# Expert tiles with plain float32 weights as the stationary operand, and a combine by diagonal matrices

## What was changed

The eight routed experts' first weights stay in float32, in `w13_all`; only the two shared experts' are split. For each tile VectorE copies its expert's weights, 128x512, to one of four buffers (`stage`), two tiles ahead. They are the stationary operand in four 128x128 pieces, the transposed rows move, and the product comes out transposed, so that it isn't split and not transposed again. Four PSUM banks serve the first products in place of two. Expert numbers are read for 24 tiles at a time, by TensorE and by VectorE. The loop over turns is written out. GpSimd's tiny instruction ahead of each indirect DMA is gone. The combine makes 64 diagonal matrices of the tokens' weights (VectorE for four blocks, ScalarE for four); TensorE multiplies them with the two results and adds these in PSUM, VectorE applies the gain and adds x. Seven products that nothing reads stand on TensorE between the tiles and the combine.

```diff
-AHEAD, BEHIND_T, BEHIND_D = 2, 2, 3
+AHEAD, BEHIND = 2, 2
+LOAD = 2
+DIAG_LATE, KEEP = 4, 7
...
-        w13_hi = sb("w13_hi", [P, NFF, NC * 2 * P], F32R)
-        w13_lo = sb("w13_lo", [P, NFF, NC * 2 * P], F32R)
+        w13_hi = sb("w13_hi", [P, NSH, NC * 2 * P], F32R)
+        w13_lo = sb("w13_lo", [P, NSH, NC * 2 * P], F32R)
+        w13_all = sb("w13_all", [P, NEXP, NC * 2 * P])
...
+        t_h = vT[:, :].rearrange("p (r n) -> p r n", n=P)
+        stage = [a[:, n, :] for a in (qS, gate) for n in range(2)]
...
+        y_second = sb("y_second", [P, NB, TB])
+        y_in = [w13_all, y_second]
+        total = S
+        diag = [a.rearrange("p (k t n) -> p k t n", t=NT, n=P) for a in
+                (*parts(work, *[2 * TB] * 5), *parts(w2_gain[:, :, :, :].rearrange("p b c n -> p (b c n)"), *[2 * TB] * 2),
+                 qT[:, :, :].rearrange("p a n -> p (a n)"))]
...
         def turns(eng, body):
-            body(0, True, False)
-            with eng.Fori(1, TURNS - 1) as q:
-                body(q, False, False)
-            body(TURNS - 1, False, True)
+            for q in range(TURNS):
+                body(q, q == 0, q == TURNS - 1)
...
+        def expert_numbers(j, engine):
+            return nc.values_load_multi_w_load_instructions(
+                tile_expert[0:1, bass.ds(j, LOAD * U)], engines=(engine,), min_val=0, max_val=NEXP - 1,
+                skip_runtime_bounds_check_because="the table holds minima with NEXP - 1")[1]
...
-            sp.dma_start(w13, w13T).then_inc(ld["w13"], 16)
+            sp.dma_start(w13, w13T[:, 0:NSH, :]).then_inc(ld["w13"], 16)
             sp.dma_start(w2_sb[:, :, :, :], w2T).then_inc(ld["w2"], 16)
+            sp.dma_start(w13_all[:, :, :], w13T[:, NSH:, :]).then_inc(ld["w13_all"], 16)
...
             def first(q, u):
                 j = q * U + u
-                e = experts[BEHIND_D + u]
-                wait(pe, s_thi, j + 1)
-                wait(pe, s_tlo, j + 1)
-                wait(pe, s_tG, j - 1)
-                w = bass.ds(e * 2 * HID, 2 * HID)
-                pe.matmul(ff[u % 2][:, :], t_lo[:, u % RING, :], w_hi[:, w], start=True, stop=False)
-                pe.matmul(ff[u % 2][:, :], t_hi[:, u % RING, :], w_hi[:, w], start=False, stop=False)
-                pe.matmul(ff[u % 2][:, :], t_hi[:, u % RING, :], w_lo[:, w], start=False, stop=True).then_inc(s_tf1, 1)
-            def G_T(q, u):
+                wait(pe, s_th, j + 1)
+                wait(pe, s_staged, j + 1)
+                wait(pe, s_tG, j - RING + 1)
+                for c in range(2 * NC):
+                    ins = pe.matmul(ff[u % RING][:, c * P:(c + 1) * P], stage[u % RING][:, c * P:(c + 1) * P], t_h[:, u % RING, :],
+                                    start=True, stop=True)
+                ins.then_inc(s_tf1, 1)
+            def second(q, u):
                 j = q * U + u
+                if j % (LOAD * U) == 0:
+                    experts[:] = expert_numbers(j, mybir.EngineType.PE)
+                e = experts[j % (LOAD * U)]
+                bank = (ybank, obank)[u % 2]
                 wait(pe, s_tG, j + 1)
-                wait(pe, s_tGT, j - 1)
-                for c in range(NC):
-                    ins = pe.transpose(ff[2 + u % 2][:, c * P:(c + 1) * P], t_G[:, u % RING, c * P:(c + 1) * P], ident[:, :])
-                ins.then_inc(s_tGt, 1)
-            def second(q, u, column=None):
-                j = q * U + u
-                e = experts[BEHIND_D + u - (0 if column is None else column)]
-                bank = (ybank, obank)[u % 2]
-                wait(pe, s_tGT, j + 1)
                 wait(pe, s_ty, j - 1)
                 for c in range(NC):
-                    ins = pe.matmul(bank[:, 0:P], t_GT[:, u % RING, c * P:(c + 1) * P],
+                    ins = pe.matmul(bank[:, 0:P], t_G[:, u % RING, c * P:(c + 1) * P],
                                     w_2[:, bass.ds(e * HID + c * P, P)], start=(c == 0), stop=(c == NC - 1))
                 ins.then_inc(s_tf2, 1)
             def body(q, start, end):
-                experts[:] = nc.values_load_multi_w_load_instructions(
-                    tile_expert[0:1, bass.ds(q * U, U + BEHIND_D)], engines=(mybir.EngineType.PE,), min_val=0,
-                    max_val=NEXP - 1, skip_runtime_bounds_check_because="the table holds minima with NEXP - 1")[1]
                 for u in range(U):
                     first(q, u)
                     step(rows_T, q, u, AHEAD, start, end)
-                    step(G_T, q, u, -BEHIND_T, start, end)
-                    step(lambda q, s: second(q, s, U if s > u else 0), q, u, -BEHIND_D, start, end)
+                    step(second, q, u, -BEHIND, start, end)
                 if end:
-                    for n in range(BEHIND_D):
-                        if n >= BEHIND_D - BEHIND_T:
-                            G_T(q, U - BEHIND_D + n)
-                        second(q, U - BEHIND_D + n)
+                    for n in range(BEHIND):
+                        second(q, U - BEHIND + n)
...
+            for _ in range(KEEP):
+                pe.matmul(at[0][:, :], ident[:, :], xall[:, 0:NT, :].rearrange("p t n -> p (t n)"), start=True, stop=True)
+            for b in range(NB):
+                if b < DIAG_LATE:
+                    pe.wait_ge(s_diag, b + 1)
+                else:
+                    pe.wait_ge(s_diag_late, b - DIAG_LATE + 1)
+                pe.wait_ge(s_yin[b], 32)
+                wait(pe, s_fin, b - len(sum_banks) + 1)
+                for t in range(NT):
+                    for k in range(2):
+                        ins = pe.matmul(sum_banks[b % len(sum_banks)][:, t * P:(t + 1) * P], diag[b][:, k, t, :],
+                                        y_in[k][:, b, t * P:(t + 1) * P], start=(k == 0), stop=(k == 1))
+                ins.then_inc(s_sum, 1)
...
+            for b in range(DIAG_LATE, NB):
+                for k in range(2):
+                    for t in range(NT):
+                        ins = act.activation(diag[b][:, k, t, :], ident[:, :], ACT.Copy,
+                                             scale=wt[:, k, b * NT + t:b * NT + t + 1])
+                ins.then_inc(s_diag_late, 1)
...
-                    wait(pool, s_tcar, j)
                     wait(pool, s_ty, j + 1)
                     wait(pool, s_trow[u], 16 * q + 16)
-                    pool.tensor_tensor(carrier[:, 3:4], keep[:, 0:1], keep[:, 0:1], ALU.mult).then_inc(s_tcar, 1)
                     pool.indirect_dma_start(
                         out=y_dram[:, :], out_offset=bass.IndirectOffsetOnAxis(ap=rows[:, u, P:P + 1].bitcast(I32), axis=0),
                         in_=y_sb[:, u, :], in_offset=None).then_inc(s_yrow[u], 16)
             turns(pool, body)
-            for b in range(NB):
-                pool.wait_ge(s_sum, b + 1)
-                tot = total[:, b, :].rearrange("p (t n) -> p t n", n=P)
-                pool.tensor_tensor(tot, tot, gain_b[:, b // BPB, :].unsqueeze(1).broadcast_to([P, NT, P]), ALU.mult) \
-                    .then_inc(s_fin, 1)
...
-            def lo(q, u):
+            experts = []
+            dve.wait_ge(ld["w13_all"], LD["w13_all"])
+            dve.wait_ge(s_table, 1)
+            w_all = w13_all[:, :, :].rearrange("p e n -> p (e n)")
+            def bring(q, u):
                 j = q * U + u
-                wait(dve, s_thi, j + 1)
+                if j % (LOAD * U) == 0:
+                    experts[:] = expert_numbers(j, mybir.EngineType.DVE)
                 wait(dve, s_tf1, j - RING + 1)
-                dve.tensor_tensor(t_lo[:, u % RING, :], at[u % 2][:, 0:P], t_hi[:, u % RING, :].bitcast(F32), ALU.subtract) \
-                    .then_inc(s_tlo, 1)
+                dve.tensor_copy(stage[u % RING], w_all[:, bass.ds(experts[j % (LOAD * U)] * 2 * HID, 2 * HID)]).then_inc(s_staged, 1)
             def gated(q, u):
                 j = q * U + u
                 wait(dve, s_tsilu, j + 1)
-                wait(dve, s_tGt, j - RING + 1)
-                dve.tensor_tensor(t_G[:, u % RING, :], ff[u % 2][:, HID:2 * HID], t_silu[:, u % 2, :], ALU.mult) \
+                wait(dve, s_tf2, j - RING + 1)
+                dve.tensor_tensor(t_G[:, u % RING, :], ff[u % RING][:, HID:2 * HID], t_silu[:, u % 2, :], ALU.mult) \
                     .then_inc(s_tG, 1)
-            def take_GT(q, u):
-                j = q * U + u
-                wait(dve, s_tGt, j + 1)
-                wait(dve, s_tf2, j - RING + 1)
-                dve.tensor_copy(t_GT[:, u % RING, :], ff[2 + u % 2][:, 0:HID]).then_inc(s_tGT, 1)
             def body(q, start, end):
                 for u in range(U):
-                    step(take_GT, q, u, -BEHIND_T, start, end)
+                    step(bring, q, u, AHEAD, start, end)
                     gated(q, u)
-                    step(lo, q, u, AHEAD, start, end)
-                if end:
-                    for n in range(BEHIND_T):
-                        take_GT(q, U - BEHIND_T + n)
             for u in range(AHEAD):
```

(106 more changed lines are left out.)

5 lines of the change are left out of this document (removed).

## The computation

```python
def _ffn(x, w1, w2, w3):
    return silu(x @ w1.T) * (x @ w3.T) @ w2.T          # x: 4096 x 128, hidden 256
logits = xf @ router_w.T + expert_bias
rw, sel = top_k(logits, 2);  rw = softmax(rw)
out = shared(xf) + sum_over_e(combine[:, e] * _ffn(xf, w1[e], w2[e], w3[e]))
x = x + gb * out
```

## Where the time went without the edit

| what | value |
| --- | --- |
| time, median of 3 runs (lowest, highest) | 496.24 us (494.22, 497.65) |
| profiled execution: its time, its span | 499.39 us, 497.5 us |
| busy in the span: TensorE, VectorE, ScalarE, GpSimd | 397.1, 363.7, 200.5, 293.2 us |
| 380 to 400 us, tiles: busy TensorE, VectorE, ScalarE, GpSimd; granted clock | 17.98, 11.43, 9.96, 14.46 of 20 us; 1.00 |
| 470 to 480 us, combine: the same | 0, 8.13, 6.75, 6.14 of 10 us; 0.50 |
| GpSimd's part of the split of the first weights | 10 instructions, 1286 ns median, 37 to 69 us |
| GpSimd's issue of one indirect DMA in the tiles | 984 ns mean, 72 times |

### One profiled run, no edit

One profiled execution on the slowest core, in us unless ns is written; L12 is line 12 of the kernel. 1 busy time (PEld: TensorE's weight loads), 2 busy tenths in 40 slices (PEclk: granted clock), 3 DMA queues, 4 the chain that ended last, 5 costly groups with the idle time before them and its releaser, 6 DMA issues. The chain is left out here.

```text
span 497.5 us, 8690 instructions
## 1 busy us (share of the span) xinstructions
PE 397.1 (80%) x2116; PEld 309.3 (62%) x2117; DVE 363.7 (73%) x1029; ACT 200.5 (40%) x502; POOL 293.2 (59%) x338
## 2 busy tenths in 40 slices
PE   3684956879989999999989898787998988998000
PEld 2452543656776886877858577576887877887000
DVE  5889698798799899898999964562655655655194
ACT  4445303235345265352423231522554544554250
POOL 2157463525967857577486755471776767778262
PEclk9998787959999999998999975988999999999555
DMA  9800000000000100000001010031322323231692
GB/s 264 349 1 0 1 1 0 2 0 2 16 23 6 34 11 17 22 7 33 13 5 33 6 44 27 18 85 48 87 82 81 85 74 90 75 84 49 179 258 84
DMA packets 32965, 28.57 MB, mean 57 GB/s; under 512 B 4362, under 2 KB 29970, under 8 KB 32658
## 3 DMA queue, kind: packets, MB, share of 16 engines
q1 hardware_dynamic: 28578, 19.20, 13.5%
q0 software_dynamic: 4352, 8.95, 5.4%
HBM read 17.10 MB, written 12.10 MB: 59 GB/s over the span
## 5 line engine op out<-in xcount | busy, mean ns | idle before, releaser
L1128 POOL TENSOR_TENSOR qS<-S,qT 128x512 f32<-128x512 f32 x56 | 71.6, 1280 | 42.3 <-PE obank L559 32.0
L1242 POOL DMA_INDIRECT y_dram<-S x72 | 70.8, 984 | 15.6 <-POOL carrier L1241 9.0
L559 PE MATMUL obank<-qS,gather_v 128*128 128x512 f32 x112 | 63.1, 657 | 2.3 <-POOL qS L1128 2.2
L1660 DVE COPY qS<-ff 128x256 f32<-128x256 f32 x72 | 30.6, 424 | 46.4 <-PE ff L815 45.2
L1145 POOL DMA_INDIRECT h_dram<-h,target_i x56 | 55.8, 996 | 13.4 <-issue 12.3
L546 PE MATMUL at<-vT_hi,spread_v 128*128 128x512 f32 x64 | 43.0, 672 | 13.5 <-DVE S L1379 13.5
L1366 DVE TENSOR_TENSOR at<-at,khat 128x512 f32<-128x512 f32 x64 | 43.3, 687 | 8.3 <-PE at L547 7.9
L1076 ACT ACTIVATE S<-ff 128x256 f32<-128x256 f32 x72 | 27.6, 383 | 41.5 <-PE ff L808 41.5
L806 PE MATMUL ff<-w_hi,vT_lo 128*128 x72 | 35.3, 491 | 8.4 <-DVE vT_lo L1646 5.0
L1379 DVE TENSOR_TENSOR_SCAN S<-decay,S,at 128x512 f32<-128x512 f32 x32 | 40.4, 1267 | 0.1
L1379 DVE TENSOR_TENSOR_SCAN S<-decay,at 128x512 f32<-128x512 f32 x32 | 38.5, 1207 | 0.2
(11 more groups left out here) (254 smaller groups left out, 1047.8 us busy)
## 6 DMA issues: line engine op xcount, KB each, us to landing
S<-h_dram SPq DMA_DIRECT2D x72, 64.5 KB, 1.8
work<-in_w13T SPq DMA_DIRECT2D x1, 2560.0 KB, 9.1
xall<-in_x SPq DMA_DIRECT2D x8, 256.0 KB, 5.3
w_hi<-y_dram SPq DMA_DIRECT2D x8, 256.0 KB, 5.3
w_lo<-y_dram SPq DMA_DIRECT2D x8, 256.0 KB, 5.4
out<-work SPq DMA_DIRECT2D x8, 256.0 KB, 2.3
w_sb<-in_w2T SPq DMA_DIRECT2D x1, 1280.0 KB, 12.4
y_dram<-S POOLq DMA_INDIRECT x72, 2.3
```

Of the source, the lines that this page charges most:

```text
L559: pe.matmul(obank[:, :], gather_v[:, v, :], product, start=(v == 0), stop=(v == HD - 1)).then_inc(s_red, 1)
L1128: pool.tensor_tensor(qS[:, v % 2, :], S[:, v, :], qT[:, b % 2, :], ALU.mult).then_inc(s_qS, 1)
L1242: pool.indirect_dma_start(out=y_dram[:, :], out_offset=bass.IndirectOffsetOnAxis(ap=rows[:, u, P:P + 1].bitcast(I32), axis=0), in_=y_sb[:, ...
L1660: dve.tensor_copy(t_GT[:, u % RING, :], ff[2 + u % 2][:, 0:HID]).then_inc(s_tGT, 1)
```

## A guess before measuring

The prediction took TensorE to set the pace in the tiles. Gains of 3 us (tiles), 1 (turns), 3 (up to the read-back), 4 (combine) and 1 (early split) sum to 12 us, about 484 us, range 473 to 495.

## Measured

The edit saved 4.2% of the run time.

The kernel takes 475.41 us (median of ten runs, 473.27 to 478.16) against 496.8 us for the kernel before (ten runs, 491.9 to 499.7). The ratio is 0.9582 with a 95% interval of 0.9549 to 0.9616, a gain of about 21 us. The profiled execution after took 474.0 us with a span of 472.2 us; that of before took 499.39 us, 2.6 us above its median, so the two traces lie some 4 us further apart than the times do (25.3 us by their spans).

The account below looks back on a forecast made before the run.

Parts of the forecast that it names:

- five terms: Gains expected over the kernel: tiles 3 us, turns 1, last product to read-back 3, combine 4, early split 1.
- likeliest case: Whole kernel: 484 us; faster by over 1% was given a chance of 0.74.
- A tile costs TensorE 1.43 us; 3 us back: In the tiles: TensorE takes 1.43 us a tile in place of 1.47, giving back 72 times 0.04, some 3 us.
- The feared slower outcome: In the tiles: weight loads don't hide under 128-column products, 0.25 us more a tile, about 505 us; slower had chance 0.12.
- The turns lose the branch but keep the reading; 1 us: At the turns, written out: the branch goes, expert numbers are still read, now on two engines; 1 us gained.
- From the last product to the read-back, 3 us back: Between last first product and read-back: 8.7 us falls to 6 us, with one stage less and GpSimd no longer behind.
- The combine, 4 us back: In the combine: TensorE takes the weighted sum, its 16 products fitting the pace of landing at full clock; 4 us back.
- The half clock that was feared: In the combine: the idle stretch before may lower TensorE's clock; at half clock its 16 products don't fit the landing pace.
- The shorter early split, 1 us: Early in the kernel: the shorter split of first weights gives back 1 us.

## Review

### Why the prediction was right in sum and wrong in its parts

The forecast was 484 us, 12 us of gain, from five terms. The time was 475.41 us, a gain of 21 us, inside its range of 473 to 495 and 9 us below its likeliest case. That it fell inside is in part luck: some 8 us came where 1 us was counted, while two other terms came short.

**The main cause of the measured gain is the new tile, through the starts of the turns; the combine comes second.** With the tile alone changed, and the loop, the combine and the early split as before, the kernel took 483.72 us against 496.92 us, a ratio of 0.9763 (0.9706 to 0.9819). Its trace spans 104.1 us from the first to the last part of the first product, against 113.1 us before. In the kernel as changed, the stretch from the seventh tile to the last is 94.3 us against 103.9 us, and 7.7 of these 9.6 us are at the turn starts: the five of them lost 7.9 us before, while after the two readings that fall into this stretch cost 0.2 us.

- *A tile costs TensorE 1.43 us; 3 us back.* It measured 1.45 us; with before's steady step of 1.475 that is 72 times 0.025, 1.8 us. The four float32 products with 128 moving columns took 0.89 us together, the top of the forecast span of 0.74 to 0.90, and the second product 0.45 us against 0.37 before. The forecast's sum was loose here: with 0.37 us and one transpose of 0.11 its parts give 1.22 to 1.38 us, not 1.25 to 1.45, and the measured tile lies above them. The feared slower outcome, weight loads that don't hide under short products (0.25 us more a tile, a price that no row gave), did not come: eight loads and eight passes fit in these 0.89 us.
- *The turns lose the branch but keep the reading; 1 us.* **This is the step that failed.** It took the reading of expert numbers as a cost that stays wherever it is done. In the kernel before a reading of 1.66 us stood in front of each turn's first product. With the turns written out and nothing else changed, that kernel took 493.68 us, 3.4 us less: the branch is some 0.5 us a turn, and 1.1 us a turn stayed. With the new tile in a loop and a reading at each turn, a turn's start behind a branch loses 0.3 to 0.35 us, in place of 1.6 us on average; the last reading began 1.8 us ahead of its turn's first product, which came at the even pace. With the turns of the new kernel left written out and numbers read at every turn in place of every second one it took 473.42 us, no more than the kernel as changed, and no turn's start stands out. So the reading is done while TensorE still works on queued products. Why there is enough work queued now is read from the traces, not shown by a run of its own. With the old tile, the result that a turn's last second product needed was ready 0.85 us ahead of it (436.16 for 437.01 us); with the new one, where the gated rows go into that product without a transpose and a copy in between, it was ready 1.97 us ahead (421.17 for 423.14 us). The reading began 0.5 to 0.6 us after that result in both, and takes 1.4 to 1.7 us: it outlasted the queued work before and fits in it now. The tiles of a turn left TensorE no idle time in either kernel, so the busy share there doesn't tell the two apart. The Trainium skill's "Perfetto Trace Analysis", section "Sequencer Loop", says that a sequencer (the part of an engine that steps through its program) pushes engine instructions into a queue and executes control instructions itself; the reading at 421.8 us, with a first and a second product still to run ahead of the new turn's, agrees.
- *From the last product to the read-back, 3 us back.* It came down by 1.1 us: from 455.3 to 463.97 us before, 8.7 us, and from 439.7 to 447.25 us after, 7.55 us. GpSimd's tiny instruction is gone, but VectorE builds diagonals at that very time, and GpSimd's last three issues took 1.28, 1.50 and 1.50 us. With the old combine, and so no diagonals, they took 0.96 us each, 1.4 us less in sum.
- *The combine, 4 us back.* Right in that TensorE takes the weighted sum at the pace of landing (1.78 us a block against 1.8, by the steps at which ScalarE got its blocks with the old combine put back), and somewhat short. With the old combine put back the kernel took 481.29 us, 5.9 us more by the medians and 4.4 us by the ratios to before; by the traces the read-back to the end is 8.4 us longer and the stretch ahead of it 1.4 us shorter. A block is eight products, of two passes each, not the 16 products of the forecast. The half clock that was feared came for the first block and the start of the second (granted clock 0.50 from 452 to 455 us, after 3.4 us without a product): the first took 3.2 us (451.05 to 454.30), the second 2.2, the others 1.78 us each. From the first landing on TensorE waited for nothing (16.17 us at a stretch), so it sets the end now. The chain went from VectorE and GpSimd, at 2.66 us a block, to TensorE.
- *The shorter early split, 1 us.* With the full split put back the kernel took 476.56 us, 1.15 us more, inside the range of the runs.

The parts, each from its own run, are 11.8 us for the tile, 4.4 to 5.9 for the combine, about 1 for the split. If they add, they leave 2 to 4 of 21 us for turns written out, GpSimd's tiny instruction and what isn't assigned. The kernel as changed gives some of its gain away: its 24 numbers are read among its first tiles, when little is queued, and its first six steps took 12.1 us, against 7.9 us in the three runs that read for each turn, ahead of the first tile.

Two things stay open. The tiles began at 342.2 and 340.9 us in the two traces with old tiles and between 332.45 and 337.1 us in the six with new ones. Part of that is the place of the first reading: by the seventh tile it is 350.88 and 348.57 us against 343.5 to 347.2 us. The clock doesn't explain the rest (0.91 to 0.93 up to 330 us in all eight traces), no run isolates it, and part of the 11.8 us lies there. And the loop with the tiny instruction, on top of the new tile with a reading at each turn, cost 7 us by the medians (480.44 against 473.42 us), of which the traces place less than 3 in the tiles and up to the read-back. The seven products that nothing reads were not tried alone.

### What to carry to other kernels

A cost at a loop's start, such as numbers read into registers or a branch, is not a fixed price. Here the reading cost TensorE 1.1 us a turn where its inputs were ready 0.85 us ahead, and nothing where they were ready 1.97 us ahead, longer than the reading takes; the branch fell from some 0.5 us to 0.3 to 0.35. So when a change gives the bounding engine inputs further ahead, look for every place where its sequencer does something else, and not only at the step between tiles, which here moved by 0.025 us out of 1.475. And work that is moved into an idle stretch of one engine can lengthen the last instruction of another that stands on the path, as VectorE's diagonals did with GpSimd's issues (0.96 to 1.50 us).

### What the runs showed of the hardware that was not expected

- Reading 24 numbers into TensorE's registers took 1.70 us, 15 took 1.66 to 1.69 us and 14 took 1.35 to 1.43 us; VectorE read 24 in 1.75 us and 12 in 0.85 to 0.86 us (medians). The kernel after reads 24 in its first tiles, when little work is queued, and there TensorE stood still for 1.64 us ahead of 338.06 us. The rows of its reading, of VectorE and of TensorE:

```profile
L431 DVEq TENSOR_LOAD <-tile_expert x3: 1651/1748/1970, 326.0 to 402.7; - x3
L431 PEldq TENSOR_LOAD <-tile_expert x3: 1680/1703/1802, 336.1 to 407.5; - x3
```

- The last of TensorE's readings, at 407.5 us, with tiles queued, cost 0.1 us: the second product that needs the numbers began at 409.46 us and the next tile at 410.01, 1.56 us after the last tile's 408.45.
- At a turn's start in the kernel before, the trace names VectorE as what ended TensorE's wait (1.00 us of it), though VectorE's result had been there since 438.16 us; TensorE's own reading, begun at 436.7 us and of 1.57 to 1.77 us, ended last. It has a row of its own, under TensorE's sequencer, and not in the timeline.
